# Graph attention pass: who weights the gathered rows, VectorE and ScalarE together or ScalarE alone

### What does this kernel compute?

```python
alpha_src = jnp.einsum('nhd,hd->nh', Wh, a_src)
alpha_dst = jnp.einsum('nhd,hd->nh', Wh, a_dst)
e = jax.nn.leaky_relu(alpha_src[idx_i] + alpha_dst[idx_j], NEG_SLOPE)
m = jax.ops.segment_max(e, idx_i, num_segments=N)
ex = jnp.exp(e - m[idx_i])
denom = jax.ops.segment_sum(ex, idx_i, num_segments=N)
att = ex / denom[idx_i]
out = jax.ops.segment_sum(att[:, :, None] * Wh[idx_j], idx_i, num_segments=N)
```

### What does the change do?

VectorE's operation that multiplied the rows of the first two items of a half (one broadcast product over 128 x 512 elements) is gone. ScalarE makes the messages of all 8 items, 4 operations of 128 x 64 each, so 32 for a half where it made 24. The two semaphores that told of messages become one.

```diff
 def stage_attend(nc, sb, sem, g):
-    MV = 2
...
                     pool.wait_ge(messaged, at(i, r, 1, 1 - RING))
-                    pool.wait_ge(messaged_act, at(i, r, 1, 1 - RING))
...
             def messages(i, r):
                 landed(act, i, r)
                 act.wait_ge(exped, at(i, r, 1, 1))
-                for u in range(MV, HU):
+                for u in range(HU):
                     for k in range(HEADS):
                         m = nc.scalar.activation(msg[r % 2][:, u, k, 0:HD], rows[:, r % RING, u, k * HD:(k + 1) * HD], ACT.Copy,
                                                  scale=msg[r % 2][:, u, k, HD:HD + 1])
-                m.then_inc(messaged_act, 1)
+                m.then_inc(messaged, 1)
...
             def collect(i, r, k):
                 if k == 0:
                     pe.wait_ge(messaged, at(i, r, 1, 1))
-                    pe.wait_ge(messaged_act, at(i, r, 1, 1))
...
-            def messages(i, r):
-                dve.wait_ge(exped, at(i, r, 1, 1))
-                m = msg[r % 2][:, 0:MV, :, :].rearrange("p u h d -> p (u h) d")
-                x = rows[:, r % RING, 0:MV, 0:D].rearrange("p u (h d) -> p u h d", h=HEADS)
-                vec.tensor_tensor(msg[r % 2][:, 0:MV, :, 0:HD], x, msg[r % 2][:, 0:MV, :, HD:HD + 1].to_broadcast([P, MV, HEADS, HD]), ALU.mult).then_inc(messaged, 1)
...
                 for k in range(HP):
                     if new:
                         reduce(i, r - 1, k)
-                    if mid and k == 0:
-                        messages(i, r - 2)
```

More of the change, by code:

```diff
@@ L961, in stage_attend @@
         "staged", "picked", "penned", "gathered", "adt_out", "adt", "maxed", "reduced", "carried", "placed_as", "stepped", "faded"))
-    turned, tcopied, ea_done, soft, exped, messaged, messaged_act, summed, scaled, added, consts = (sem("at_" + n) for n in (
-        "turned", "tcopied", "ea_done", "soft", "exped", "messaged", "messaged_act", "summed", "scaled", "added", "consts"))
+    turned, tcopied, ea_done, soft, exped, messaged, summed, scaled, added, consts = (sem("at_" + n) for n in (
+        "turned", "tcopied", "ea_done", "soft", "exped", "messaged", "summed", "scaled", "added", "consts"))
     ps = g["ps"]
```

### What did one profiled run look like?

How to read it: one execution, slowest core, us unless ns; L and a number is a source line. 1 busy time by engine, 2 the same in 40 slices (tenths; PEclk the granted TensorE clock), 3 DMA queues, 4 the chain that set the end, 5 groups by cost and what they waited for, 6 DMA issues and landing times. The chain is left out here.

```text
span 22964.3 us, 1508475 instructions
## 1 busy us (share of the span) xinstructions
PE 17576.6 (77%) x637604; PEld 12619.8 (55%) x637604; DVE 11085.2 (48%) x43264; ACT 7735.1 (34%) x35209; POOL 6110.2 (27%) x11376
## 2 busy tenths in 40 slices
PE   0000355556778777899999999999999999999998
PEld 0000233335555555566666666666666666666665
DVE  4340233334666666655555555555555555555555
ACT  1000000002555555344444444444444444444443
POOL 5677666632444444100000000000000000000000
PEclk9999867778777777899999999999999999999999
DMA  1000233321222222200000000000000000000000
GB/s 38 1 1 12 85 90 91 91 50 32 59 59 60 58 59 60 72 2 2 2 2 2 2 2 2 2 2 2 2 2 2 2 2 2 2 2 2 2 2 13
DMA packets 334772, 559.74 MB, mean 24 GB/s; under 512 B 141918, under 2 KB 219138, under 8 KB 333314
## 3 DMA queue, kind: packets, MB, share of 16 engines
q0 software_dynamic: 210480, 460.22, 7.6%
q1 hardware_dynamic: 124242, 98.95, 1.3%
HBM read 498.35 MB, written 60.37 MB: 24 GB/s over the span
## 5 line engine op out<-in xcount | busy, mean ns | idle before, releaser
L1461 PE MATMUL banks<-ls_wake 128*1 128x512 bf16 x65000 | 5790.9, 379 | 0.0
L1455 POOL TENSOR_TENSOR ls_d<-ls_sf,ls_cell 128x2 f32<-128x2 f32 x6250 | 1238.2, 198 | 11920.2 <-ACT ls_sf L1516 11920.2
L523 PE MATMUL banks<-ag_rows,ag_pick 128*128 128x256 f32 x3328 | 1276.4, 551 | 3554.4 <-DMA ag_rows<-y_table,ag_idx 3347.6
L1500 PE MATMUL banks<-ls_w,ls_ht 128*2 128x64 f32 x200000 | 3937.2, 219 | 1.2 <-issue 1.2
L1516 ACT ACTIVATE ls_sf<-ls_f_cols 128x2 f32<-128x2 f32 x6250 | 1278.2, 205 | 5648.4 <-DVE ls_f_cols L1552 5648.4
L1552 DVE STREAM_TRANSPOSE ls_f_cols<-banks 128x64 f32<-128x64 f32 x6250 | 1563.7, 250 | 3296.4 <-PE banks L1494 3296.4
L1500 PEld LDWEIGHTS banks<-ls_w,ls_ht 128*2 128x2 f32 x200000 | 3099.5, 85 | 1.3 <-issue 1.3
L523 PEld LDWEIGHTS banks<-ag_rows,ag_pick 128*128 128x128 f32 x3328 | 877.5, 276 | 3953.1 <-DMA ag_rows<-y_table,ag_idx 2733.6
L1494 PE MATMUL banks<-ls_w,ls_ht 128*1 128x64 f32 x100000 | 2525.8, 218 | 333.2 <-issue 0.4
L1494 PEld LDWEIGHTS banks<-ls_w,ls_ht 128*1 128x1 f32 x100000 | 1352.8, 82 | 2305.0 <-DVE ls_ht L1564 2304.3
L1505 PE MATMUL banks<-ls_w,ls_ht 128*1 128x64 f32 x100000 | 2541.1, 219 | 1.3 <-issue 1.3
(11 more groups left out here) (324 smaller groups left out, 22968.4 us busy)
## 6 DMA issues: line engine op xcount, KB each, us to landing
ag_rows<-y_table,ag_idx POOLq DMA_INDIRECT x1664
at_rows<-row_table,at_idx POOLq DMA_INDIRECT x1664
projections<-xp_out SPq DMA_DIRECT2D x49, 512.0 KB, 2.6
rec_table<-st_rec,st_idx POOLq DMA_INDIRECT x1563
ls_xp<-projections SPq DMA_DIRECT2D x1250, 12.0 KB
ls_xp<-projections SPq DMA_DIRECT2D x1250, 8.0 KB, 1.6
rec_table<-zero POOLq DMA_DIRECT2D x5, 2496.0 KB
rec_part<-rec_table SPq DMA_DIRECT2D x5, 2496.0 KB, 20.4
```

What stands on the lines that cost most here:

```text
L523: m = nc.tensor.matmul(sums[k], pick[:, u, :], rows[:, u, :], start=u == 2 * k, stop=u == 2 * k + 1)
L1461: nc.tensor.matmul(bank_wake[32 * j:32 * j + 1, :], wake[:, 0:1], wake[:, :], start=True, stop=True, tile_position=(0, 32 * j))
L1500: m = nc.tensor.matmul(bank_ig[32 * j:32 * j + 2, 0:HD], ht[:, v, c, 1 - r:3 - r], w[:, c, j, lo:lo + HD], start=False, stop=(r, c) == (1, ...
```

### How fast was the old version?

| | |
|---|---|
| time, median of 3 runs | 22940.33 us (22922.5 to 22941.63) |
| the profiled execution, its own time | 22966.01 us |
| its span in the trace | 22964.3 us |
| attention pass, first to last start of its gathers | 5562.5 to 9388.8 us |
| TensorE busy, 8200 to 8600 us | 305.76 us of 400, granted clock 0.76 |
| VectorE busy, 8200 to 8600 us | 246.75 us of 400 |
| ScalarE busy, 8200 to 8600 us | 205.19 us of 400 |
| GpSimd busy, 8200 to 8600 us | 165.28 us of 400 |

### What was expected?

ScalarE was taken to close the attention pass's loop: 399 us for the added messages, less up to 73 us of slack, gave a loss of 326 to 399 us, taken as 350. Forecast 23290 us, range 23200 to 23410 us.

### Did it help?

The edit hardly moved the run time (+0.48%).

The kernel with the change takes 23038.8 us (median of 8 runs, 23021.01 to 23056.52) against 22928.35 us (8 runs) for the kernel before: a ratio of 1.0048, 95% interval 1.0037 to 1.0059. It is slower by 110 us, 0.53 us for each of the 208 halves. The prediction was 23290 us, 350 us slower.

A forecast was written before the change was run, and what follows sets the result against it.

The forecast's parts named there:

- ScalarE closes the loop with its messages: Attention pass: TensorE waits for ScalarE's copy behind the messages; eight more add 1.92 us a half, 399 us.
- 0.35 us of slack: Halves whose first copy waits for TensorE: 27 us in 78 halves, 0.35 us a half, softening the loss by 73 us.
- The rest of the loop stays as it is: Unstated assumption: the part from second copy to softmax is TensorE's fixed work, so no change was counted there.
- Removing VectorE's product gives nothing: Product of 682 ns a half, 142 us busy: TensorE reaches its turns sooner but meets the same late copy; counted as nothing.
- A lower granted clock may cost more: After the copy, up to the next scores: TensorE idles longer, so a lower clock may come more often; no size given.
- The strongest rival: VectorE's reductions set the pace through the banks they free: 142 us come off, giving 22798 us; faster had chance 0.03.

### Why was the prediction wrong?

The direction was right and the size was not: 350 us slower was forecast, 110 us was measured. By steps:

- ScalarE closes the loop with its messages, and eight more cost 1.92 us: right, it cost 1.87 to 1.89 us. That they act through ScalarE's copy out of PSUM, where 0.35 us of slack softens them, is only half of the path. The part from the exponential to that copy did grow by what the sum had, from 6.63 to 8.19 us, 1.56 us, although the wait that was counted as slack was over-read: of 58.5 us in 78 halves the second copy had 38.7 and not 31, which leaves the first copy 0.25 us a half. But behind the messages ScalarE also stages the index that starts GpSimd's next series of gathers, and the part from the softmax to that series has no such slack: it grew from 8.06 to 9.93 us. With six gathers in a series the softmax kept a distance of 8.70 to 8.81 us from the first gather in nine halves of ten, whenever the scores were done, so there the loop closes through the gathers and not through the copy.
- The rest of the loop stays as it is: this was never said outright, but the sum took it so, and it is the step that failed. The part from the second copy to the softmax, half of the period, was counted as TensorE's fixed work. It is mostly a wait. It fell from 9.26 to 8.13 us, and that gave back 1.13 of the 1.56 us: 208 x 1.13 = 235 us, nearly the whole gap of 240 us between 350 and 110.
- Removing VectorE's product gives nothing: in the change this held. With ScalarE's extra messages alone and the product kept, the kernel was 108 us slower than before, as with the whole change. By itself the step is too simple, since the product left out alone gave 75 us.
- A lower granted clock may cost more: it did not decide. With matmuls added while TensorE waits, which raised the mean granted clock from 0.74 to 0.81, the kernel took 1.0038 of the time before, against 1.0048 for the change.
- The strongest rival, a gain of 142 us because VectorE's reductions set the pace, is excluded by the measured slowdown.

The main cause of the measured outcome is thus this. The eight messages added 1.56 us to ScalarE's part of each half up to the copy, about 325 us in all (1.87 us up to the next gathers). At the same time the wait in front of the softmax shrank by 225 us, from 1111 to 887 us over the pass. That wait is for TensorE's signal that the scores are done, and the signal is held back while GpSimd works through the gathers of a later half. With the gathers of all but the first halves left out, the wait in the kernel before fell to 248 us and its time by 844 us, to 0.9636; with six gathers instead of eight, the softmax moved with the end of the shortened series, and the time fell by 438 us. Without gathers the change gave nothing back in front of the softmax (4.63 us before it, 4.68 us after it, from second copy to softmax). Before the change nearly every half was caught: 184 of 208 softmaxes started on a wait that no nearby finished instruction ended. After it, 103 were. The longer messages delay the next series of gathers after a late half, and after the longer rest (9.75 us or more) all 100 softmaxes of the kernel after came before their series ended.

That the gathers hold the signal is shown by runs. That the length of GpSimd's rest decides which halves escape is not shown. It is a count over six traces; with 24 messages a rest of 9.75 us or more was mostly followed by a late softmax all the same (11 of 13 in the kernel before, 46 of 66 with the product left out), and with six gathers the rest stayed near 9.5 us, so that run does not test it. By what path gathers hold up a signal of TensorE is open.

The profile had the warning. In the timeline of the kernel before, both softmaxes shown follow more than 5 us of idle time marked "remote", on an operation that should have been released by TensorE's scores. A wait without a named releaser, in a loop that is priced part by part, has to be explained before its length is taken as fixed.

### What carries over to other kernels?

Price each part of a loop by what ended it, and treat a long wait with an unknown releaser as something that a change of phase can move. When an engine's extra work delays the issue of the next transfers, ask what those transfers hold up; the delay can pay part of itself back. And an experiment that removes one suspected wait also opens slack elsewhere: forecast that from the neighbours' waits, or its sum says little.

### What did the runs show of the hardware?

- Semaphore increments of VectorE and ScalarE are noted 0.01 us after the instruction's end in this pass, with or without gathers in flight. TensorE's scores had theirs noted a median of 4.4 us after their recorded end in the kernel before (6000 to 9300 us), and 0.01 us after it with the gathers left out; its turns, most of which end while GpSimd rests, had them after 0.01 us in both. Late increments came in a bunch: in the kernel after, those of the scores, two masked products and two sums, due from 8210.85 to 8216.12, all stand between 8217.92 and 8218.25, and the last gather of the series ended at 8216.42.
- In one half of the kernel before, the scores' recorded end (8218.67) and the noted increment (8222.37) lie 3.7 us apart, and without gathers the softmax followed the recorded end by 0.11 us. The Trainium skill, page "Perfetto Trace Analysis", section "Summary: the profiler window per engine type", says that TensorE's reported end is an estimate; by the half without gathers, the estimate alone does not explain 3.7 us.
- The last 13 of the 128 landing marks of a series of eight gathers are noted from 8223.80 to 8224.03 in the kernel before, 1.6 to 1.8 us after the last gather's recorded end at 8222.21. The same page, section "DMA Instruction — SWDGE (GPSIMD)", says that this end is when the last descriptor is written and not when the data has moved; the trace agrees.
- A gather takes 0.96 us with 0.30 us behind it, so a series of eight lasts 9.85 us and one of six 7.3 us, alike in all these kernels.
